# Reordering the first chunk, the drain and the last stage of a four-layer residual kernel

## The diff under test

In the first chunk the fold of the conditional values stands ahead of the gate constants, ScalarE makes all four fold copies, both value tiles come early, the bias rows move to the second slot, and a unit's feed-forward up stands ahead of the transposes; two products are cut in halves of 64 columns. In the last chunk the feed-forward up stands ahead of the context product, and the context copy behind the GELUs. In the drain the turns get own banks, one copy goes to VectorE, and the first recurrent product reads its input in place. In the last stage the input rows are regrouped, the convolution copies are indexed the other way round, GpSimd makes the read-out product, and the output rows rotate over eight banks.

```diff
+        def row_bank(m):
+            return (2, 3, 4, 5, 0, 1, 6, 7)[m % 8]
...
             for m in range(KT):
-                l1_x(0, 0, m)
+                l1_first(m)
...
-            for j in range(3):
+            for j in range(2):
                 input_rows(j, slice(T - 2, T))
-            for i in range(4):
+            input_rows(2, slice(0, T))
+            for i in range(8):
                 convolve(i)
-            input_rows(3, slice(0, T - 2))
-            input_rows(3, slice(T - 2, T))
-            for i in range(4, 8):
-                convolve(i)
+                if i == 3:
+                    input_rows(3, slice(0, T))
...
-                banks = 2 + i, 4 + i
-                pe.wait_ge(o_done[i], 2 * j)
+                if j == 1 and i == 0:
+                    pe.wait_ge(b_done, 4)
+                    pe.wait_ge(ct_done, 4)
+                banks = [row_bank(4 * j + 2 * h + i) for h in range(2)]
+                pe.wait_ge(o_done[i], count(2 * (j - 1)))
...
-                dve.tensor_copy(conv[:, :, 8 * i:8 * i + 8].rearrange("p b d -> p d b"),
-                                psum[:, 2 + 2 * (i % 2), :].rearrange("p (d b) -> p d b", b=B)
+                dve.tensor_copy(conv[:, :, 8 * i:8 * i + 8],
+                                psum[:, 2 + 2 * (i % 2), :].rearrange("p (d b) -> p b d", b=B)
                                 ).then_inc(conv_done[0], 1)
...
                 scan(j)
-                read_out(j)
...
             steps_in(2)
+            steps_in(3)
             states(1)
-            steps_in(3)
+            states(2)
             out_copy(0)
-            states(2)
+            states(3)
             out_copy(1)
-            states(3)
             out_copy(2)
             out_copy(3)
...
+            for j in range(4):
+                pool.wait_ge(scan_done, j + 1)
+                pool.wait_ge(ct_done, j + 1)
+                apart(pool)
+                pool.tensor_tensor(y3[:, j, :], st3[:, j % 2, :], ct[:, j, :], ALU.mult).then_inc(yy_done, 1)
...
                 for k in range(KT):
-                        x = mm(psum[:, 3, jk * B:(jk + 1) * B], wg[:, k, jk * P:(jk + 1) * P], condT[:, k, :],
-                               start=k == 0, stop=k == 1)
+                        for h in range(2):
+                            x = mm(psum[64 * h:64 * h + 64, 3, jk * B:(jk + 1) * B],
+                                   wg[:, k, jk * P + 64 * h:jk * P + 64 * h + 64], condT[:, k, :],
+                                   start=k == 0, stop=k == 1)
...
+                filling = isinstance(c, int) and c == 0
                 if first_slot(c, p, 0):
+                    fold_values(0)
                     gate_constants()
-                    fold_values(0)
                     value_tile(0, 0)
+                    value_tile(0, 1)
+                if first_slot(c, p, 1):
                     bias_rows()
                 if summed:
                     ff_down(*summed)
-                if fed:
+                if fed and not filling:
                     turn_x1(*fed)
                 if projected:
                     project(*projected)
                 if closed:
                     out_proj(*closed)
+                if fed and filling:
+                    turn_x1(*fed)
+                    ff_up(*fed)
                 if opens(c):
                     transposes(c, p)
...
+                    if last and p > 0:
+                        ff_up(*fed)
                     pv(c, p)
-                if fed:
+                if fed and not filling and not (opens(c) and last and p > 0):
                     ff_up(*fed)
...
-                    copy_context(c, p)
+                    if not last or p == 0:
+                        copy_context(c, p)
                     if p < 3 or not last:
                         seed_mask(PAIRS * c + p + 1)
                 if fed:
                     gelu(*fed)
+                if opens(c) and last and p > 0:
+                    copy_context(c, p)
```

More of the change, by code:

```diff
@@ L460, in sp_tail @@
                 j, h, i = m // 4, m // 2 % 2, m % 2
-                sp.wait_ge(o_done[m % 2], m // 2 + 1)
+                sp.wait_ge(o_done[m % 2 if m < 15 else 0], m // 2 + 1 if m < 15 else 9)
                 sp.dma_start(out_tiles[8 * h + 2 * j + i], out_rows_sb[:, m]).then_inc(st_out, 16)
@@ L473, in product, with l1_first @@
                 return x
+            def l1_first(m):
+                pe.wait_ge(xout_done, KT * UNITS)
+                pe.wait_ge(seed1_done, 1)
+                for k in range(KT):
+                    for c in range(P // COLS):
+                        mm(psum[COLS * c:COLS * c + COLS, 0, m * P:(m + 1) * P].rearrange("p (s b) -> p s b", b=B),
+                           wx1[:, k, m * P + COLS * c:m * P + COLS * c + COLS],
+                           xT_all[:, k, :, 0:2].rearrange("p b s -> p s b"),
+                           start=False, stop=False, skip_group_check=True)
             def both(rows):
@@ L519, in input_rows @@
                     pe.wait_ge(x3all_done, T)
+                    pe.wait_ge(og_done, T)
                 elif j == 0:
@@ L524, in input_rows @@
                     pe.wait_ge(x3all_done, T - 2)
-                elif j == 3:
-                    pe.wait_ge(og_done, T)
                 for k in range(KT):
@@ L560, in group @@
                     if not before(g, NG - 1):
-                        for j in ((0,), (1, 2))[i]:
-                            input_rows(j, slice(0, T - 2))
+                        input_rows(i, slice(0, T - 2))
             pe.wait_ge(ld2, LD2)
             for m in range(KT):
-                l1_x(0, 0, m)
+                l1_first(m)
             l1_h(0, 0, 0)
@@ L723, in dve_tail @@
                 dve.wait_ge(conv_ps, i + 1)
-                dve.tensor_copy(conv[:, :, 8 * i:8 * i + 8].rearrange("p b d -> p d b"),
-                                psum[:, 2 + 2 * (i % 2), :].rearrange("p (d b) -> p d b", b=B)
+                dve.tensor_copy(conv[:, :, 8 * i:8 * i + 8],
+                                psum[:, 2 + 2 * (i % 2), :].rearrange("p (d b) -> p b d", b=B)
                                 ).then_inc(conv_done[0], 1)
-                if i == 3:
-                    inputs(3)
+                if i in (2, 4):
+                    inputs(i // 2 + 1)
             def softplus(j):
@@ L745, in scan @@
                                        ).then_inc(scan_done, 1)
[L747 to L750, removed]
             def out_copy(j):
-                dve.wait_ge(yo_ps, 4 * j + 2)
-                for m in (4 * j, 4 * j + 2):
-                    dve.tensor_copy(out_rows_sb[:, m].rearrange("p q n -> p (q n)"), psum[:, 2 + m % 4, :]
+                for m in (4 * j, 4 * j + 2) if j < 3 else (12, 14, 15):
+                    dve.wait_ge(yo_ps, 4 * j + (2 if m < 15 else 4))
+                    dve.tensor_copy(out_rows_sb[:, m].rearrange("p q n -> p (q n)"), psum[:, row_bank(m), :]
                                     ).then_inc(o_done[0], 1)
@@ L878, in act_tail @@
                 act.wait_ge(conv_ps, i + 1)
-                ac(conv[:, :, 64 + 8 * i:64 + 8 * i + 8].rearrange("p b d -> p d b"),
-                   psum[:, 3 + 2 * (i % 2), :].rearrange("p (d b) -> p d b", b=B), ACT.Copy
+                ac(conv[:, :, 64 + 8 * i:64 + 8 * i + 8],
+                   psum[:, 3 + 2 * (i % 2), :].rearrange("p (d b) -> p b d", b=B), ACT.Copy
                    ).then_inc(conv_done[1], 1)
@@ L900, in out_copy @@
                 act.wait_ge(yo_ps, 4 * j + 4)
-                for m in (4 * j + 1, 4 * j + 3):
-                    ac(out_rows_sb[:, m].rearrange("p q n -> p (q n)"), psum[:, 2 + m % 4, :], ACT.Copy
+                for m in (4 * j + 1, 4 * j + 3) if j < 3 else (13,):
+                    ac(out_rows_sb[:, m].rearrange("p q n -> p (q n)"), psum[:, row_bank(m), :], ACT.Copy
                        ).then_inc(o_done[1], 1)
@@ L988, in first_slot, with x1_last, x2_late, x1_places @@
             return isinstance(c, int) and c == 0 and p == n
+        def x1_last(u):
+            return isinstance(u, int) and u == UNITS - 1
+        def x2_late(u):
+            return isinstance(u, int) and u >= UNITS - 3
+        def x1_places(u):
+            return [psum[:, 5 if x1_last(u) else 3, k * P:(k + 1) * P] for k in range(KT)]
+        def x2_places(u):
+            if x1_last(u):
+                return psum[:, 4, 0:P], psum[:, 5, 0:P]
+            return [psum[:, 4 if x2_late(u) else 3, k * P:(k + 1) * P] for k in range(KT)]
+        def out_place(u, m):
+            return psum[:, 3 + m if x1_last(u) else 3, m * P:(m + 1) * P]
         @block.sync
@@ L1119, in gate_constants @@
                         for k in range(KT):
-                            x = mm(psum[:, 3, 2 * i + m:2 * i + m + 1], w[:, k, m * P:(m + 1) * P], col(b, k),
-                                   start=k == 0, stop=k == 1)
+                            for h in range(2):
```

(83 more changed lines are left out.)

## The program it belongs to

```python
# x: (64, 64, 256) f32, cond: (64, 256) f32
x = x + L0(x, cond)               # attention over 64 steps (16 heads) and over 4 tokens made of cond,
                                  # gate, layer norm, GELU feed-forward, layer norm, product with Wout
x = x + L1(x, cond)               # h = tanh(h @ Wh + x_t @ Wx + b), 64 steps
x = x + L2(x, cond)               # LSTM, 64 steps
x = x + L3(x, cond[:, None, :])   # u = x @ Ws + bs; conv over cond -> softplus B, tanh C;
                                  # s = decay * s + dt * B * u; y = C * s; y @ Wo + bo
```

## The kernel as it stood

| what | value |
|---|---|
| median of three runs | 975.39 us |
| the profiled execution: its time, its span | 977.35 us, 975.6 us |
| PE, DVE, ACT, POOL busy, share of the span | 96%, 57%, 54%, 21% |
| PE busy in 25 to 60 us, granted clock | 26.68 of 35.00 us, 0.79 |
| PE busy in 60 to 100 us, granted clock | 38.04 of 40.00 us, 0.93 |
| PE busy in 500 to 540 us, granted clock | 39.72 of 40.00 us, 1.00 |
| PE busy in 600 to 615 us, granted clock | 11.56 of 15.00 us, 0.78 |
| PE busy in 960 to 976 us, granted clock | 10.27 of 16.00 us, 0.92 |

### Profiler output for the unedited kernel

How to read it: one execution, slowest core, us unless ns; L and a number is a source line. 1 busy time by engine, 2 the same in 40 slices (tenths; PEclk the granted TensorE clock), 3 DMA queues, 4 the chain that set the end, 5 groups by cost and what they waited for, 6 DMA issues and landing times.

```text
span 975.6 us, 33765 instructions
## 1 busy us (share of the span) xinstructions
PE 933.5 (96%) x13588; PEld 800.4 (82%) x13588; DVE 554.8 (57%) x1330; ACT 522.7 (54%) x1238; POOL 207.8 (21%) x329
## 2 busy tenths in 40 slices
PE   9879999999999999999999898999999999999796
PEld 5647877888878888778778777999999999999554
DVE  2675766866866766776766743243443434433656
ACT  1236576675665756657566553344444444444663
POOL 2023132231322222232231312111111111111230
PEclk9879999999999999999999999899999999999998
DMA  9621222222321322122221031022212100000005
GB/s 289 184 74 24 65 68 44 66 68 42 91 55 42 92 43 79 50 43 86 54 53 44 1 94 56 23 46 48 46 36 48 35 15 14 13 17 18 11 1 173
DMA packets 73309, 57.37 MB, mean 59 GB/s; under 512 B 42656, under 2 KB 57888, under 8 KB 73248
## 3 DMA queue, kind: packets, MB, share of 16 engines
q1 hardware_dynamic: 73248, 56.52, 22.1%
HBM read 35.39 MB, written 12.71 MB: 49 GB/s over the span
## 4 chain that ended last, share of the span: by engine, by line
PE 84%; DVE 8%; issue 3%; ACT 3%; SPq 1%; DMA 1%; POOL 0%; ACTq 0%; DVEq 0%; POOLq 0%
PE psum L471 30%; PE psum L1299 12%; PE psum L1308 10%; PE psum L1202 3%; PE psum L1182 3%; PE psum L1170 2%; PE psum L1163 2%; PE psum L1217 2%; PE psum L1317 2%; PE psum L1260 2%; PE psum L1263 2%; PE psum L1236 2%; PE psum L1269 1%; PE psum L1209 1%; PE psum L1264 1%
## 5 line engine op out<-in xcount | busy, mean ns | idle before, releaser
L471 PEld LDWEIGHTS psum<-arena 128*64 128x64 f32 x7744 | 292.5, 138 | 3.5 <-issue 2.0
L471 PE MATMUL psum<-arena 128*64 128x64 f32 (+1 forms) x7744 | 293.6, 239 | 1.7 <-issue 1.6
L1299 PE MATMUL psum<-arena 128*128 128x128 f32 x1024 | 122.5, 278 | 2.4 <-ACT arena L1649 1.8
L1299 PEld LDWEIGHTS psum<-arena 128*128 128x128 f32 x1024 | 116.7, 192 | 5.6 <-issue 3.4
L1308 PE MATMUL psum<-arena 128*128 128x256 f32 x512 | 118.9, 385 | 0.6 <-ACT arena L1679 0.6
L1308 PEld LDWEIGHTS psum<-arena 128*128 128x128 f32 x512 | 94.6, 190 | 13.6 <-ACT arena L1679 0.8
L1462 DVE TENSOR_REDUCE arena<-psum 128x16 f32<-128x1024 f32 x32 | 39.2, 1225 | 109.8 <-PE psum L1209 109.7
L1754 POOL TENSOR_TENSOR arena<-arena 128x256 f32<-128x256 f32 x32 | 23.4, 731 | 285.0 <-DVE arena L1498 285.0
L803 ACT ACTIVATE arena<-psum 128x256 f32<-128x256 f32 x64 | 24.7, 385 | 100.3 <-PE psum L471 100.3
L1679 ACT ACTIVATE arena<-psum,arena 128x128 f32<-128x128 f32 x256 | 71.8, 373 | 8.5 <-PE psum L1299 8.2
L654 DVE TENSOR_TENSOR arena<-arena 128x128 f32<-128x128 f32 x64 | 18.9, 295 | 86.7 <-ACT arena L803 86.7
(11 more groups left out here) (157 smaller groups left out, 1594.2 us busy)
## 6 DMA issues: line engine op xcount, KB each, us to landing
arena<-in_xT SPq DMA_DIRECT2D x16, 512.0 KB, 4.4
vw_dram<-arena SPq DMA_DIRECT2D x32, 256.0 KB, 4.0
arena<-vw_dram SPq DMA_DIRECT2D x64, 128.0 KB, 2.7
arena<-arena SPq DMA_DIRECT2D x64, 64.0 KB, 2.4
arena<-in_x_nat SPq DMA_DIRECT2D x8, 512.0 KB, 4.2
arena<-arena SPq DMA_DIRECT2D x128, 32.0 KB, 2.9
arena<-taps_dram SPq DMA_DIRECT2D x16, 256.0 KB, 3.6
out<-arena SPq DMA_DIRECT2D x16, 256.0 KB, 2.3
```

The source lines that it names most:

```text
L471: x = mm(psum[COLS * c:COLS * c + COLS, bank, at:at + n], w[:, COLS * c:COLS * c + COLS], src, start=False, stop=stop, skip_group_check=True)
L1299: x = mm(psum[:, 6 + half, j * P:(j + 1) * P], w1[:, k, f * P:(f + 1) * P], x1T[:, k, :], start=k == 0, stop=k == 1)
```

## Expected

TensorE was taken to bound the middle (PE 96% of the span), with gains only where it waits: 4.5 us first chunk, 4 us drain, 5.5 us last stage. Sum 14 us: 975.4 to 961.4, shaded to 962 us, range 955 to 970.

## Timing with the edit

The edit saved 1.0% of the run time.

The changed kernel takes 964.87 us (median of four runs, 962.22 to 966.74) against 975.58 us of the kernel before (four runs), a ratio of 0.9896 with a 95% interval of 0.9875 to 0.9917: 10.7 us faster. The profiled execution has a span of 961.7 us against 975.6 us, which overstates the gain: the traced execution of before took 977.35 us, near the top of its timed runs.

What follows compares the result with a forecast made beforehand.

Steps and rivals of the forecast that it cites:

- 4.5 in the first chunk: First chunk: 4 us gained in slot 0, about 1 us given back in slot 1, 1.5 us from feed-forward filling later waits.
- 4 in the drain: Last chunk and drain: 2 us from feed-forward first, 2 us from own banks, split copy and first recurrent product without staging copy.
- 5.5 in the last stage: Last stage: some 2 us from the convolution copies over eight rounds, and 3.5 us together from the output changes.
- The main step: First chunk, slot 0: bias rows delay a nearly ready softmax; moving them into the next slot's 3.69 us idle gains 4 us.
- The 3.8 us read for the bias rows: First chunk: bias rows hold TensorE from 35.89 to 39.65; this time moves into the next slot.
- The 1 us given back in slot 1: First chunk, slot 1: about 1 us lost because VectorE now copies the bias rows between shift and sums.
- The half-width products: First chunk: the half-width condition products may still wait for loads, so they were given no gain.
- The 1.5 us from the feed-forward filling later waits: First chunk: feed-forward moved ahead fills later waits of TensorE, 1.5 us gained.
- The 2 us for the feed-forward ahead of the context product: Last chunk: feed-forward first fills waits of about 1.46 us per slot; 2 us taken for three slots.
- the wait of the scores: Last chunk: the context copy queues behind eight GELUs and holds the next scores; also named among reasons for ending not faster.
- The premise on the copies: Last stage: convolution copies take 1.38 us; reading strided and writing runs brings them below the products, some 2 us over eight rounds.
- The output part: Last stage: multiply leaves VectorE's chain, two output copies leave the last rows' way, GpSimd gives back about 0.5 us; together 3.5 us.

## Afterwards

### Why the prediction was right, and which of its terms were not

The forecast was 962 us (955 to 970), from a sum of 14 us: 4.5 in the first chunk, 4 in the drain, 5.5 in the last stage. The kernel takes 964.87 us, 10.7 us less than before. It is faster chiefly because the two ends of the first layer's pipeline became shorter: TensorE waits less there, and some products of the first chunk got shorter. Timed alone, the drain's changes give 4.2 us by the medians (3.4 by the ratio) and the first chunk's 3.5 us, both together 8.7 us (974.73 to 966.05 us); the last stage's changes give 1.4 us, timed twice.

**First chunk, 4.5 us forecast, 3.5 us measured.** The main step was that the bias rows hold TensorE while the softmax is nearly ready, and fit into the next slot's idle time. That held: slot 0, the first of the chunk, fell from between 16.8 and 18.2 us to between 13.4 and 13.8 us, and the transposes there now wait for the softmax. The 3.8 us read for the bias rows were those of one trace, with a granted clock of 0.66 from 30 to 40 us; in the other three traces with the old first chunk they hold TensorE for 2.6 us. The 1 us given back in slot 1, where VectorE copies the bias rows, is not shown apart from the clock: the slot took 13.9 to 14.7 us, and now takes 13.2 us at a granted clock of 1.00 and 14.7 to 16.2 us in three traces where its first products run at 0.54 to 0.58. The half-width products were given nothing and gained: 64 products of 64 columns take 2.08 us where 32 of 128 columns took 3.68 to 3.79, and the first scores start about 1.9 us sooner. The 1.5 us from the feed-forward filling later waits missed, since it took the slots of the first chunk as alike. In slot 2 there was room, and the slot became about 3.6 us shorter; in two of the four old traces 1.6 us of that are products behind a wait of 3.2 us, which ran 3.4 to 3.5 us at a granted clock of 0.56 instead of 1.9 us. In slot 3 the feed-forward up waits 1.97 us for the sum of the unit before, then takes 5.4 instead of 3.8 us at a granted clock of 0.69, and holds up transposes that were ready: 23.0 instead of 19.1 us, and 18.0 instead of 16.0 us in the slot after, because the GELUs then stand ahead of the next exponential. With the feed-forward ahead in slot 2 only, the kernel takes 956.84 us, 17.8 us less than the kernel before; of what that is better than the whole change, 5.0 us are shown in those two slots, and in the traces the rest lies ahead of that edit and goes with the clock. The steady chunks, which the forecast took to be left alone, gained 1.7 us, about 0.4 us in the second slot of each. There each half of the feed-forward up has got a wait of its own; that this did it is argued from the place alone.

**Drain, 4 us forecast, 4.2 us measured, but made up otherwise.** The 2 us for the feed-forward ahead of the context product came to nothing: the last chunk takes 64.09 to 64.24 us against 64.04 to 64.44. Three waits of 1.4 to 1.5 us ahead of the context product and one of 0.57 us behind the last of them went, and the scores of the next slot wait 1.78 us for the context copy behind the GELUs, twice. In all, TensorE is idle 1.3 us less; but behind one of the new waits the granted clock falls (0.74 for 6.5 us), and the same products keep it busy for 60.6 us instead of 59.2. The forecast had named the wait of the scores; the slower products behind it were not in it. The turns' own banks, the copy split between two engines, a feed-forward sum that VectorE takes earlier and the first recurrent product read in place gave 3.7 us instead of 2 (which of them how much was not tried): from the drain's first feed-forward down to the recurrent layers the kernel takes 28.9 us against 32.5 to 33.0.

**Last stage, 5.5 us forecast, 1.4 us measured: the mis-sized term.** The premise on the copies held: reading the convolution with a stride and writing runs, a copy takes 0.69 us on VectorE and 0.63 on ScalarE, where writing with a stride took 1.27 and 1.31 us. But the eight rounds gained about 1 us with it in three traces and nothing in the fourth, not 2 us (from the last recurrent products to the turns 21.5 to 21.7 and 22.9 us, against 22.2 to 23.0 before), as TensorE then stops inside the convolution with no wait recorded, 1.5 to 2.7 us against at most 0.52 us before. The output part gained 2.2 us in the traces, not 3.5. GpSimd's multiply takes 1.27 us against 0.69 on VectorE. The Trainium skill ("GPSIMD Engine Reference", section 4.1, Engine selection) puts elementwise work with two inputs at about twice VectorE's time on GpSimd; the trace has 1.84 times. And the output copies did not leave the chain: those of the first group stand behind the third scan on VectorE until 947.20 us, and from there eight sets of output products, 1.06 us each, keep TensorE busy to the end. So a chain on VectorE was shortened until TensorE set the end. Beyond that, the traces show 1.9 to 3.2 us gained in this stage where the runs show 1.4; in which part the untraced executions lose the rest is open. By the runs the gain is 2.6 us where the mean granted clock of the execution was 0.990 or more, and 1.2 us below.

The 10.7 us lie within the range since two of the three terms were nearly right as sums; the 4.1 us too many in the last stage are the error, and inside the other two terms larger gains than forecast stood against losses that were not forecast, so that these two sums came out near is partly luck. Alone, the three parts add up to 9.1 us; where the other 1.6 us come from is not shown.

### What to carry to other kernels

Work moved ahead into a wait pays only if its own inputs are ready there: see what the moved product waits for, in each place of the pipeline, and what queues behind it on the next engine. Take a wait away only together with the question which one ends last then; waits of 1.46 us ahead of the context product became waits of 1.78 us ahead of the scores, and what idle time was saved went to products that ran at a lower clock behind one of them. And compare ramps over several traces: one pair of traces showed 6.4 us for a part that is worth 3.5.

### What the runs showed of the hardware

- The clock granted to TensorE in the first 100 us differs between executions of the same code: with an unchanged first chunk the scores of the second chunk started at 91.99, 93.57, 93.76 and 96.81 us. From 50 to 60 us, the granted clock was 0.60 in the last of these and 0.71 to 0.83 in the others.
- Products behind a wait of TensorE sometimes ran at a lower clock, and the stretch then lost more than the wait. After 1.97 us idle in slot 3, 32 products took 5.43 to 5.44 us instead of 3.84 (granted clock 0.69, three traces). Behind the first of two waits of 1.78 us in the last chunk 16 products took 3.72 us (1.00), behind the second 4.51 us (0.74).
- The stride of a copy out of PSUM cost nothing on the reading side (688 ns a 128x512 copy on VectorE, as long as the 0.69 us of output copies without one) and nearly doubled it on the writing side (1274 ns); on ScalarE the same copies took 625 and 1312 ns. The Trainium skill ("SBUF — State Buffer", section "Door 1: The DMA port swizzle") says that each access in SBUF that crosses to a new 16-byte line pays a penalty; the writes with a stride agree, with 586 ns more.
- Products of 64 by 64 in the four quarters of the array ran 128 in 2.09 us, 16 ns each, and streams of them stopped for 0.4 to 1.45 us at a time with no wait recorded.
- A VectorE operation of 0.69 us took 0.81 and 0.93 us where it ran beside GpSimd's multiply.
